# Exponentials taken bank by bank in the half steps with a short job, and the read of the shift one step behind its write

## The chip, the core and the metric

The kernel runs on one core of a Trainium2 chip. The metric is the device time of one execution in microseconds. Two runs of the kernel before took 1430.57 and 1433.09 us, the median is 1431.83 us.

## What is computed

A batch of 16 sequences of 512 rows and 128 columns goes through a layer norm and then, side by side, through relative-position attention (16 heads of 8 columns) and a feed-forward net with weights of +1 and -1; both are added to the input.

```python
pe = sinusoidal_pe(S, Dm)
xn = (x - mu) / jnp.sqrt(var + 1e-05) * ln_g + ln_b
q, k, v = (xn @ W + b for each of Wq, Wk, Wv).reshape(B, S, H, dh)
p = (pe @ Wp).reshape(S, H, dh)
content = jnp.einsum('bihd,bjhd->bhij', q + u_bias, k)
pos = _relative_shift(jnp.einsum('bihd,jhd->bhij', q + v_bias, p))
attn = jax.nn.softmax((content + pos) * scale, axis=-1)
head = jnp.einsum('bhij,bjhd->bihd', attn, v).reshape(B, S, Dm)
return head @ Wo + bo
...
x = x + attention(xn) + ffn(xn)      # ffn: three products with relu between
```

`_relative_shift` pads each row of 512 position scores with one zero and reads the padded block again with another row length.

## The kernel before, in words

A unit is one head of one sequence: 256 units, 16 in a batch. The order is written out by hand in half steps h; a unit enters every second half step, so a batch has 32 half steps, and "place 4" below is the half step with h mod 32 = 4. A job (a transposition, a projection, a layer of the net, an output) is attached to a half step by the tables `EARLY`, `FRONT`, `MIDDLE`, `BACK` and `END`, so that TensorE has each batch's other work spread between the attention of the units. Each engine runs its own loop over the same half steps, and semaphores hold them together.

In one half step TensorE does, in this order (the loop at L891): two position products (`positions`, L848, into both banks of `ps_pos`) interleaved with two content products (`content`, L860, into both banks of `ps_con`, six units behind); `turn` for half a unit k (L872: eight transposes of 128 x 128, four into each of the two banks of `ps_pt`); the job of the step; in every second half step the products with the values of two halves (`values`, L886, 32 small products).

- ScalarE: copies the positions out of both banks in one instruction of 1024 columns (L519), takes the Exp of both banks of `ps_pt` in one instruction (L533, `s_exp` counts it), then evacuates the job (`take_job`, such as L497 and L502).
- VectorE: per content block a sum with the shifted position scores and a row minimum (L692), then the subtraction of that minimum (L700); it also copies the values' sums (L685) and takes the jobs V, TO, WO and TY.
- SP issues all DMAs of the middle: in step n the write of unit n-1's position scores to `shift` in DRAM (L341, when they are copied out), then the read of a unit's shifted scores back into `sc_sb` (L351), which waits until that unit's write has landed and until the slot (one of six) was transposed (`s_pt`). `READ_LAG` says how many units the read stands behind the write in this queue. `pos_sb` has four slots; ScalarE's copy for unit u waits until the write of unit u-4 has landed.

`turn` of half k waits for the Exp of half k-1 (`s_exp`), since both use the same two banks, and, for the first half of a unit, for VectorE's subtraction of two half steps earlier (`s_sub`). Content waits until VectorE has read its bank (`s_ttr`); positions wait until ScalarE has copied theirs (`s_pe`).

Of the kernel before, what the change touches and what calls it, by code (L numbers as in the profile page):

```python
# [17 lines left out]
def attention_mlp(nc, x, consts, stack_w, wp, pe_t, k0, k1, k2, out):  # L18
# [10 lines left out]

    READ_LAG = 2
    CONTENT_LAG = 6
    TURN_H = 2 * CONTENT_LAG + 5
    VALUES_H = TURN_H + 1
# [9 lines left out]
    with ExitStack() as ctx:  # L45
# [121 lines left out]
        def wait(eng, s, n):  # L167
            if n > 0:
                eng.wait_ge(s, n)
# [34 lines left out]
        def parts(h):  # L204
            return AT.get(h, [])
# [73 lines left out]
        def pt_banks(k):  # L279
            return ps_pos if k >= TWO_PT and (k - TWO_PT) % 2 == 0 else ps_pt  # L280

        def pt_half(k):

            k = 2 * (k % (N_PT // 2))
            return pt_sb[:, k:k + 2, :]
# [25 lines left out]
        @block.sync  # L311
        def _(sp):
            def load_x(b):
                wait(sp, s_out, 16 * (b - N_X + 1))
                sp.dma_start(x_sb[:, b % N_X].rearrange("p t d -> p (t d)"), chunks(x[b].rearrange("s d -> (s d)"))) \
                  .then_inc(s_x[b % N_X], 16)

            load_x(0)
            sp.dma_start(wp_sb[:, :], wp).then_inc(s_wp, 16)
            sp.dma_start(pe_sb[:, :], pe_t).then_inc(s_enc, 16)  # L320
            sp.dma_start(wk, stack_w[:, GROUPS * P:2 * GROUPS * P]).then_inc(s_wk, 16)
            for dst, src in ((k0_u8, k0), (k1_u8, k1), (k2_u8, k2)):
                sp.dma_start(dst, src.rearrange("(a p) n -> p a n", p=P)).then_inc(s_wb, 16)
            load_x(1)
            load_x(2)

            for n in STEPS:
                it, slot = n // 16, n % 16
                if it >= 2 and slot == 2:
                    sp.wait_ge(s_jev, ev("TY", it - 2))  # L330
                    sp.dma_start(chunks(out[it - 2].rearrange("s d -> (s d)")),
                                 x_sb[:, (it - 2) % N_X].rearrange("p t d -> p (t d)")).then_inc(s_out, 16)
                if 1 <= it and it + 2 < B and slot == 5:
                    load_x(it + 2)
                u = unit(n, 1)
                if u is not None:
                    sp.wait_ge(s_pe, score_halves(2 * u + 3))
                    if u >= N_SHIFT:
                        v = u - N_SHIFT
                        sp.wait_ge(s_in[v % N_SC], 16 * (v // N_SC + 1))  # L340
                    sp.dma_start(chunks(shift[u % N_SHIFT]),  # L341
                                 pos_sb[:, u % N_POS].rearrange("p t c -> p (t c)")) \
                      .then_inc(s_out_w[u % N_POS], 16)
                v = unit(n, 1 + READ_LAG)
                if v is not None:
                    sp.wait_ge(s_out_w[v % N_POS], 16 * (v // N_POS + 1))
                    wait(sp, s_pt, 2 * (v - N_SC + 1))
                    if v == N_SC - 1:
                        sp.wait_ge(s_whl, 1)
                        sp.wait_ge(s_job, max(job(n, 0, GROUPS - 1) for n in ("PG", "QG")))  # L350
                    sp.dma_start(sc_sb[:, v % N_SC].rearrange("p t c -> p (t c)"),  # L351
                                 chunks(shift[v % N_SHIFT, S:S + S * S])) \
                      .then_inc(s_in[v % N_SC], 16)
            for k in range(2):
                sp.wait_ge(s_tail["x"], k + 1)
                sp.dma_start(chunks(out[B - 1].rearrange("s d -> (s d)"))[:, :, 2 * k * D:2 * (k + 1) * D],
                             x_sb[:, (B - 1) % N_X, 2 * k:2 * k + 2, :].rearrange("p t d -> p (t d)")) \
                  .then_inc(s_out, 16)
            sp.wait_ge(s_out, 16 * (B + 1))
# [90 lines left out]
        def _(act):  # L450
# [57 lines left out]
            for h in HALVES:  # L508
                todo = sorted(blocks(h, 0), key=lambda v: v[0] % N_POS)
                if todo:  # L510
                    act.wait_ge(s_pos, score_halves(h))
                    for u, t in todo:
                        if t == 0 and u >= N_POS:
                            act.wait_ge(s_out_w[u % N_POS], 16 * (u // N_POS))
                    to = [pos_sb[:, u % N_POS, t, 1:PITCH] for u, t in todo]
                    if len(to) == 2:
                        to = bass.AP(tensor=to[0].tensor, offset=to[0].offset,
                                     ap=[to[0].ap[0], [to[1].offset - to[0].offset, 2], [1, S]])
                        act.copy(to, ps_pos[:, :, :]).then_inc(s_pe, 1)  # L519
                    else:  # L520
                        act.copy(to[0], ps_pos[:, 0, :]).then_inc(s_pe, 1)
                if ACT_COPY * GROUP + GROUP - 1 in [k // 2 for k in valued(h - 1) if k % 2]:
                    k = ACT_COPY
                    act.wait_ge(s_av, 2 * GROUP * (k + 1))
                    act.wait_ge(s_job, job("TO", (k - 2) // GROUPS, (k - 2) % GROUPS))
                    act.copy(o_sb[:, k % 2, :, :], ps_av[:, :, :]).then_inc(s_oev, 1)
                for k in turned(h):
                    u, i = divmod(k, 2)
                    act.wait_ge(s_pt, k + 1)
                    if k == 0:  # L530
                        act.wait_ge(s_wf, 3)
                    wait(act, s_av, k - 2)
                    act.activation(pt_half(k), pt_banks(k)[:, :, :], ACT.Exp, scale=-1.0) \  # L533
                       .then_inc(s_exp, 1)
                for j in taken(h):
                    take_job(*j)
                for name, b, c in taken(h - 1):
                    if name == "TZ" and b > 0:
                        act.wait_ge(s_jev, ev("TZ", b))
                        raw = act_sb[:, ACTS[("TZ", b, 0)] % N_ACT, :]  # L540
                        act.copy(z_t[:, :].rearrange("d (a q t) -> d t q a", a=4, t=NT),
                                 raw.rearrange("d (t q a) -> d t q a", a=4, t=NT)).then_inc(s_zt, 1)
# [168 lines left out]
        def _(pe):  # L711
# [95 lines left out]
            def do_job(name, b, c, part, many):  # L807
                if (name, b, c) == ("TO", B - 1, GROUPS - 1):
                    keep(4)
                if name == "LAST":  # L810
                    pe.wait_ge(s_exp, 2 * UNITS)
                    last_rows(b)
                    return
                k, todo = job(name, b, c), job_parts(name, b, c)
                first, end = (0, len(todo)) if many == 1 else ((0, LONG), (LONG, len(todo)))[part]
                if part == 0 and (name, b, c) not in BANK:
                    wait(pe, s_jev, banked[0])
                    banked[0] = ev(name, b, c)
                if part == 0 and (name, b, c) in BANK:
                    if name == "PG" and c == 0:  # L820
                        warm(3)
                        pe.wait_ge(s_enc, 16)
                        pe.wait_ge(s_bias, 2)
                    if name == "PG" and c >= 2:
                        pe.wait_ge(s_ps, c - 1)
                    if name == "QG" and c == 0:
                        pe.wait_ge(s_wq, 16)
                        pe.wait_ge(s_jev, ev("TZ", 0))
                    if name == "QG" and c == 1:
                        pe.wait_ge(s_qs, 1)  # L830
                    if name == "KG":
                        pe.wait_ge(s_bias, 3)
                for i in range(first, end):
                    last = todo[i]()
                if end == len(todo):
                    last.then_inc(s_job, 1)
# [26 lines left out]
            def turn(u, i):  # L863
# [2 lines left out]
                k = 2 * u + i  # L866
                if k == TWO_PT:
                    pe.wait_ge(s_pe, score_halves(2 * UNITS + 1))
                wait(pe, s_exp, k - (k > TWO_PT))
                for j in (2 * i, 2 * i + 1):  # L870
                    for t in range(NT):
                        last = pe.transpose(pt_banks(k)[:, j % 2, t * P:(t + 1) * P],  # L872
                                            sc_sb[:, u % N_SC, t, j * P:(j + 1) * P], id_sb)
                last.then_inc(s_pt, 1)

            def values(u, i):
                b, h = u // H, u % H
                if i == 0:
                    if h == 0:
                        pe.wait_ge(s_jev, ev("V", b))  # L880
                    if h % 4 == 0:
                        wait(pe, s_oev, u // 4)
                pe.wait_ge(s_exp, 2 * u + i + 1)
                for j in (2 * i, 2 * i + 1):
                    for t in range(NT):
                        last = pe.matmul(ps_av[32 * t:32 * t + DH + 1, h % 4, :], v_sb[:, b % 2, j, h, :],  # L886
# [99 lines left out]
```

## Time and profile before

| | |
|---|---|
| median of two runs | 1431.83 us |
| the profiled execution | 1433.67 us, span 1431.9 us |
| TensorE matmul, share of the span | 99% |
| VectorE, ScalarE, GpSimd | 92%, 85%, 60% |
| granted TensorE clock | 0.998 on the mean |
| DMA | 550 MB, 384 GB/s on the mean |
| a write of the shift, issue to landing | 1026 KB, 9.0 us on the median, 256 of them |
| a read of the shift | 1024 KB, 10.9 us, 256 of them |

A busy TensorE is not TensorE at its best: the ends of its matmuls are modelled and cover waits. The distance between the starts of two instructions tells more. A wait for several semaphores is put down to the one that the profile saw last.

### The profile page before, as it was taken

Reading aid. Unit: us, or ns where it says so; the run is one execution under the profiler, and the core shown is the slowest. Engines: PE = TensorE matmul, PEld = TensorE weight load, DVE = VectorE, ACT = ScalarE, POOL = GpSimd, SP = SyncE. Lnnn points to the kernel's source line nnn. Section 1 sums busy time; section 2 is a strip of 40 time slices with the busy share of each in tenths; the row PEclk is TensorE's granted clock in tenths of the full one; section 3 lists DMA queues with packets and bytes.
Section 4 is the critical chain, followed back from the end, with each engine's and each line's share of the span. In section 5 each row is a group of like instructions: output and inputs, shape, how many; then the busy total and the mean of one; then the engine's idle time right before and its main releaser. Section 6 shows DMA issues by size and latency. Waiting matters only on the chain.

```text
span 1431.9 us, 42220 instructions
## 1 busy us (share of the span) xinstructions
PE 1411.5 (99%) x16170; PEld 999.7 (70%) x16170; DVE 1315.3 (92%) x3489; ACT 1210.8 (85%) x1365; POOL 864.3 (60%) x1321
## 2 busy tenths in 40 slices
PE   8999999999999999999999999999999999999998
PEld 4567777776777767677776776767777676777766
DVE  6799999999899998999999899998999999999986
ACT  5688988889888888988889898888988889888874
POOL 5665756758476565756758476575755667465400
PEclk9999999999999999999999999999999999999999
DMA  5999999999999999999999999999999999999992
GB/s 199 372 395 403 391 392 406 392 405 393 401 395 393 405 395 398 396 395 400 390 407 395 405 390 394 405 393 402 392 400 400 390 405 393 403 385 397 402 402 98
DMA packets 80872, 550.45 MB, mean 384 GB/s; under 512 B 9376, under 2 KB 10528, under 8 KB 15136
## 3 DMA queue, kind: packets, MB, share of 16 engines
q1 hardware_dynamic: 80240, 547.06, 97.2%
q8 instruction: 129, 2.11, 0.6%
q10 hardware_dynamic: 432, 0.69, 0.2%
q14 instruction: 71, 0.58, 0.1%
HBM read 274.57 MB, written 273.15 MB: 383 GB/s over the span
## 4 chain that ended last, share of the span: by engine, by line
PE 90%; DVE 6%; issue 2%; DMA 1%; ACT 1%; SPq 0%; ACTq 0%
PE ps_pt L872 33%; PE ps_av L886 18%; PE ps_pos L848 14%; PE ps_job L775 12%; PE ps_job L739 4%; DVE sc_sb L700 3%; DVE sc_sb L692 2%; PE ps_job L729 2%; PE ps_job L754 1%; PE ps_job L750 1%; PE ps_job L762 1%; PE ps_job L745 1%; PE ps_con L860 1%; DMA sc_sb<-shift 1%; PE ps_av L717 1%
## 5 line engine op out<-in xcount | busy, mean ns | idle before, releaser
L692 DVE CUSTOM_DVE_ANT_0 sc_sb<-ps_con,sc_sb 128x512 f32<-128x512 f32 x1024 | 663.1, 684 | 88.6 <-PE ps_con L860 75.7
L519 ACT COPY pos_sb<-ps_pos 128x1024 f32<-128x1024 f32 x510 | 518.8, 1017 | 176.0 <-PE ps_pos L848 174.2
L700 DVE TENSOR_SCALAR sc_sb<-sc_sb,nmax 128x512 f32<-128x512 f32 x1024 | 581.8, 600 | 0.1
L872 PE MATMUL ps_pt<-c_sb,sc_sb 128*128 128x128 f32 x4048 | 551.2, 279 | 9.7 <-DVE sc_sb L700 5.8
L533 ACT ACTIVATE pt_sb<-ps_pt 128x1024 f32<-128x1024 f32 x506 | 522.2, 1032 | 18.9 <-PE ps_pt L872 18.5
L872 PEld LDWEIGHTS ps_pt<-c_sb,sc_sb 128*128 128x128 f32 x4048 | 433.5, 141 | 136.4 <-issue 97.5
L886 PE MATMUL ps_av<-pt_sb,v_sb 128*9 128x128 f32 x8192 | 272.9, 273 | 0.1
L860 PE MATMUL ps_con<-k_stack,q_stack 26*128 26x512 f32 x1024 | 264.4, 496 | 1.6 <-DVE nmax L692 1.4
L423 POOL CAST h<-act_sb 128x256 fp32r<-128x256 f32 x256 | 99.1, 415 | 269.6 <-ACT act_sb L502 265.7
L848 PE MATMUL ps_pos<-p_stack,q_stack 26*128 26x512 f32 x1024 | 260.2, 496 | 1.3 <-ACT pos_sb L519 0.7
L886 PEld LDWEIGHTS ps_av<-pt_sb,v_sb 128*9 128x9 f32 x8192 | 197.6, 90 | 71.9 <-issue 71.4
L848 PEld LDWEIGHTS ps_pos<-p_stack,q_stack 26*128 26x128 f32 x1024 | 97.2, 181 | 176.1 <-issue 110.0
L426 POOL TENSOR_TENSOR h<-act_sb,h 128x256 fp32r<-128x256 f32 x256 | 193.4, 776 | 0.0
L775 PE MATMUL ps_job<-h,w 128*128 128x512 f32 x640 | 190.5, 419 | 0.0
L407 POOL TENSOR_TENSOR q_stack<-act_sb,c_sb 128x256 fp32r<-128x256 f32 x124 | 74.2, 619 | 145.2 <-ACT act_sb L497 145.2
L775 PEld LDWEIGHTS ps_job<-h,w 128*128 128x128 f32 x640 | 109.2, 191 | 15.7 <-issue 0.7
L407 POOL TENSOR_TENSOR k_stack<-act_sb,c_sb 128x256 fp32r<-128x256 f32 x126 | 77.5, 637 | 57.6 <-ACT act_sb L497 54.1
L411 POOL TENSOR_TENSOR q_stack<-act_sb,q_stack 128x256 fp32r<-128x256 f32 x124 | 111.4, 918 | 0.0
L411 POOL TENSOR_TENSOR k_stack<-act_sb,k_stack 128x256 fp32r<-128x256 f32 x126 | 107.9, 876 | 0.0
L860 PEld LDWEIGHTS ps_con<-k_stack,q_stack 26*128 26x128 f32 x1024 | 100.6, 182 | 6.8 <-DVE nmax L692 5.4
L502 ACT ACTIVATE act_sb<-ps_job,col 128x512 f32<-128x512 f32 x128 | 87.8, 686 | 0.5 <-PE ps_job L775 0.5
L692 DVE DVE_READ_ACCUMULATOR2_ANT nmax<- 128x1 f32 x1024 | 82.8, 81 | 0.0
(116 smaller groups left out, 1018.3 us busy)
## 6 DMA issues: line engine op xcount, KB each, us to landing
shift<-pos_sb SPq DMA_DIRECT2D x256, 1026.0 KB, 9.0
sc_sb<-shift SPq DMA_DIRECT2D x256, 1024.0 KB, 10.9
x_sb<-in_x SPq DMA_DIRECT2D x16, 256.0 KB, 11.2
out<-x_sb SPq DMA_DIRECT2D x15, 256.0 KB, 10.9
c_sb<-in_consts ACTq DMA_DIRECT2D x1, 288.0 KB, 6.8
sc_sb<-in_wp SPq DMA_DIRECT2D x1, 256.0 KB, 5.3
sc_sb<-in_stack_w ACTq DMA_DIRECT2D x1, 256.0 KB, 5.7
heads<-in_pe_t SPq DMA_DIRECT2D x1, 256.0 KB, 6.1
```

The source lines that it names most:

```text
L407: pool.tensor_tensor(dst[:, cut], src[:, cut], low.broadcast_to([P, S // len(CUTS)]), ALU.mult) \
L411: last = pool.tensor_tensor(dst[:, cut], src[:, cut], dst[:, cut].bitcast(F32), ALU.subtract)
L426: last = pool.tensor_tensor(dst[:, 1, cut], src[:, cut], dst[:, 0, cut].bitcast(F32), ALU.subtract)
L519: act.copy(to, ps_pos[:, :, :]).then_inc(s_pe, 1)
L533: act.activation(pt_half(k), pt_banks(k)[:, :, :], ACT.Exp, scale=-1.0) \
L692: dve.tensor_tensor_reduce(sc_sb[:, m % N_SC, t, :], ps_con[:, k, :], sc_sb[:, m % N_SC, t, :], -SCALE, 3.4e38, ALU.add, ALU.min, nmax[:, ...
L700: dve.tensor_scalar(sc_sb[:, m % N_SC, t, :], sc_sb[:, m % N_SC, t, :], nmax[:, m % N_SC, t:t + 1], None, ALU.subtract).then_inc(s_sub, 1)
L775: return pe.matmul(ps_job[:, :], lhs, src[:, a, hl, :], start=(a == 0 and hl == 0), stop=(a == len(before) - 1 and hl == 1))
L848: ins = pe.matmul(ps_pos[:, bank, :], QS[rows, g, t * P:(t + 1) * P], PS[rows, g, :], start=True, stop=True)
L860: pe.matmul(ps_con[:, bank, :], QS[rows, g, t * P:(t + 1) * P], KS[rows, g, :], start=True, stop=True).then_inc(s_con, 1)
L872: last = pe.transpose(pt_banks(k)[:, j % 2, t * P:(t + 1) * P], sc_sb[:, u % N_SC, t, j * P:(j + 1) * P], id_sb)
L886: last = pe.matmul(ps_av[32 * t:32 * t + DH + 1, h % 4, :], v_sb[:, b % 2, j, h, :], pt_half(2 * u + i)[:, j % 2, t * P:(t + 1) * P], star ...
```

## The change

The Exp of a half k goes bank by bank (two instructions of 512 columns) where k is odd and its half step holds nothing but jobs QG or TO, or no job; elsewhere it stays one instruction, and counts two on `s_exp`. `turn` waits for its two banks apart and counts `s_pt` for each. `READ_LAG` is 1, so the read of a unit stands behind the write of the next unit.

```diff
-    READ_LAG = 2
+    READ_LAG = 1
...
+        def bank_by_bank(k):
+
+            work = parts(k + TURN_H)
+            return k % 2 == 1 and 0 < k < SINGLE and all(j[0] in ("QG", "TO") for j in work)
...
-                    wait(sp, s_pt, 2 * (v - N_SC + 1))
+                    wait(sp, s_pt, NT * (v - N_SC + 1))
...
-                    act.wait_ge(s_pt, k + 1)
+                    act.wait_ge(s_pt, 2 * k + 2 - bank_by_bank(k))
...
-                    act.activation(pt_half(k), pt_banks(k)[:, :, :], ACT.Exp, scale=-1.0) \
-                       .then_inc(s_exp, 1)
+                    if bank_by_bank(k):
+                        act.activation(pt_half(k)[:, 0, :], pt_banks(k)[:, 0, :], ACT.Exp, scale=-1.0).then_inc(s_exp, 1)
+                        act.wait_ge(s_pt, 2 * k + 2)
+                        act.activation(pt_half(k)[:, 1, :], pt_banks(k)[:, 1, :], ACT.Exp, scale=-1.0).then_inc(s_exp, 1)
+                    else:
+                        act.activation(pt_half(k), pt_banks(k)[:, :, :], ACT.Exp, scale=-1.0).then_inc(s_exp, 2)
...
-                    pe.wait_ge(s_exp, 2 * UNITS)
+                    pe.wait_ge(s_exp, 4 * UNITS)
...
-                wait(pe, s_exp, k - (k > TWO_PT))
                 for j in (2 * i, 2 * i + 1):
+                    wait(pe, s_exp, 2 * (k - (k > TWO_PT)) - 1 + j % 2)
...
-                last.then_inc(s_pt, 1)
+                    last.then_inc(s_pt, 1)
...
-                pe.wait_ge(s_exp, 2 * u + i + 1)
+                pe.wait_ge(s_exp, 2 * (2 * u + i + 1))
```

SP's queue at the start of the program, before: writes (`shift<-pos_sb`) of units 0, 1 and 2, then a read (`sc_sb<-shift`) behind each; `s_pout` is the landing of a write, its number the slot of the unit that is read.

```order
L341 DMA shift<-pos_sb 32x4x2052 [waits s_pe] x3
L351 DMA sc_sb<-shift 128x1x2048 [waits s_pout0]
L341 DMA shift<-pos_sb 32x4x2052 [waits s_pe]
L351 DMA sc_sb<-shift 128x1x2048 [waits s_pout1]
L341 DMA shift<-pos_sb 32x4x2052 [waits s_pe]
L351 DMA sc_sb<-shift 128x1x2048 [waits s_pout2]
```

The same place of SP's queue in the change:

```order
L346 DMA shift<-pos_sb 32x4x2052 [waits s_pe] x2
L356 DMA sc_sb<-shift 128x1x2048 [waits s_pout0]
L346 DMA shift<-pos_sb 32x4x2052 [waits s_pe]
L356 DMA sc_sb<-shift 128x1x2048 [waits s_pout1]
L346 DMA shift<-pos_sb 32x4x2052 [waits s_pe]
L356 DMA sc_sb<-shift 128x1x2048 [waits s_pout2]
```

The read of unit 0 stands behind the write of unit 1 instead of that of unit 2, and so on for every unit.

ScalarE in places 4 and 5 of the second batch (half steps 36 and 37), before: copy of the positions, Exp, job QG, then the next half step's copy and Exp.

```order
L519 COPY pos_sb<-ps_pos 128x2x512 [waits s_pout2,s_pos]
L533 ACTIVATE pt_sb<-ps_pt 128x1024 [waits s_av,s_pt]
L497 ACTIVATE act_sb<-ps_job,c_sb 128x512 [waits s_hl,s_job]
L519 COPY pos_sb<-ps_pos 128x2x512 [waits s_pos]
L533 ACTIVATE pt_sb<-ps_pt 128x1024 [waits s_av,s_pt]
```

The same two half steps on ScalarE in the change:

```order
L524 COPY pos_sb<-ps_pos 128x2x512 [waits s_pout2,s_pos]
L539 ACTIVATE pt_sb<-ps_pt 128x512 [waits s_av,s_pt]
L541 ACTIVATE pt_sb<-ps_pt 128x512 [waits s_pt]
L502 ACTIVATE act_sb<-ps_job,c_sb 128x512 [waits s_hl,s_job]
L524 COPY pos_sb<-ps_pos 128x2x512 [waits s_pos]
L543 ACTIVATE pt_sb<-ps_pt 128x1024 [waits s_av,s_pt]
```

The Exp of half step 36 is two instructions; the rest keeps its order.

TensorE at the end of half step 36 and in half step 37, before: the job QG, positions and content, then the transposes of `turn` and the job TO.

```order
L729 MATMUL ps_job<-z_hl,wq_hl 128x512 x2
L848 MATMUL ps_pos<-p_stack,q_stack 128x512 [waits s_pe]
L860 MATMUL ps_con<-k_stack,q_stack 128x512 [waits s_ttr]
L848 MATMUL ps_pos<-p_stack,q_stack 128x512
L860 MATMUL ps_con<-k_stack,q_stack 128x512 [waits s_ttr]
L872 MATMUL ps_pt<-c_sb,sc_sb 128x128 [waits s_exp,s_sub]
L872 MATMUL ps_pt<-c_sb,sc_sb 128x128 x7
L754 MATMUL ps_job<-c_sb,o_sb 128x128 [waits s_oev,s_jev]
```

The same place on TensorE in the change:

```order
L738 MATMUL ps_job<-z_hl,wq_hl 128x512 x2
L857 MATMUL ps_pos<-p_stack,q_stack 128x512 [waits s_pe]
L869 MATMUL ps_con<-k_stack,q_stack 128x512 [waits s_ttr]
L857 MATMUL ps_pos<-p_stack,q_stack 128x512
L869 MATMUL ps_con<-k_stack,q_stack 128x512 [waits s_ttr]
L881 MATMUL ps_pt<-c_sb,sc_sb 128x128 [waits s_exp,s_sub]
L881 MATMUL ps_pt<-c_sb,sc_sb 128x128 x3
L881 MATMUL ps_pt<-c_sb,sc_sb 128x128 [waits s_exp]
L881 MATMUL ps_pt<-c_sb,sc_sb 128x128 x3
L763 MATMUL ps_job<-c_sb,o_sb 128x128 [waits s_oev,s_jev]
```

The wait for the Exp stands twice, ahead of the first and of the fifth transpose.

## Rows read from the trace of the kernel before

**Rows 1.** The page: packets of all DMAs; the chain that ended last, by engine.

```profile
DMA packets 80872, 550.45 MB, mean 384 GB/s; under 512 B 9376, under 2 KB 10528, under 8 KB 15136
...
PE 90%; DVE 6%; issue 2%; DMA 1%; ACT 1%; SPq 0%; ACTq 0%
```

**Rows 2.** Timeline of TensorE, places 1 and 5: start us, us, line, operation, idle before.

```profile
1044.62 0.50 PE L848 MATMUL ps_pos<-p_stack,q_stack 26*128 26x512 f32 x1
...
1045.98 0.60 PE L758 MATMUL ps_job<-c_sb,y_t 128*128 128x128 f32 x4
...
1055.47 0.49 PE L848 MATMUL ps_pos<-p_stack,q_stack 26*128 26x512 f32 x1
...
1056.05 1.06 PE L872 MATMUL ps_pt<-c_sb,sc_sb 128*128 128x128 f32 x8
1056.95 0.60 PE L754 MATMUL ps_job<-c_sb,o_sb 128*128 128x128 f32 x4
```

**Rows 3.** Timeline of ScalarE: the Exp of places 4 and 24.

```profile
1054.88 1.03 ACT L533 ACTIVATE pt_sb<-ps_pt 128x1024 f32<-128x1024 f32 x1
...
1109.20 1.02 ACT L533 ACTIVATE pt_sb<-ps_pt 128x1024 f32<-128x1024 f32 x1
```

**Rows 4.** Timeline of TensorE: transposes of place 25, second content of place 27.

```profile
1110.37 1.07 PE L872 MATMUL ps_pt<-c_sb,sc_sb 128*128 128x128 f32 x8 [0.34 <-DVE sc_sb L700]
...
1115.12 0.49 PE L860 MATMUL ps_con<-k_stack,q_stack 26*128 26x512 f32 x1
```

**Rows 5.** Chain in order of time, 30 to 60 us: start us, us, what.

```profile
33.20 11.04 DMA sc_sb<-shift
```

**Rows 6.** Timeline of TensorE, half steps 13 to 17 of the start.

```profile
38.97 0.49 PE L848 MATMUL ps_pos<-p_stack,q_stack 26*128 26x512 f32 x1
39.44 0.49 PE L860 MATMUL ps_con<-k_stack,q_stack 26*128 26x512 f32 x1
...
45.01 0.50 PE L860 MATMUL ps_con<-k_stack,q_stack 26*128 26x512 f32 x1 [0.41 <-DVE nmax L692]
...
47.59 0.79 PE L860 MATMUL ps_con<-k_stack,q_stack 26*128 26x512 f32 x1 [0.98 <-DVE nmax L692]
...
48.92 2.93 PE L775 MATMUL ps_job<-h,w 128*128 128x512 f32 x6
...
56.45 0.66 PE L762 MATMUL ps_job<-c_sb,x_sb 128*128 128x128 f32 x4 [1.20 <-ACT act_sb L502]
```

**Rows 7.** Stretches: length, busy of PE, PEld, DVE, ACT, POOL; granted clock, DMA share, GB/s.

```profile
46.00:50.00 4.00, 3.02 (x8) 1.71 (x8) 4.00 (x8) 1.02 (x1) 3.52 (x5) 0.65 1.01 297
```

**Rows 8.** Groups of ScalarE of 512 columns: busy us, mean ns, idle before.

```profile
L502 ACT ACTIVATE act_sb<-ps_job,col 128x512 f32<-128x512 f32 x128 | 87.8, 686 | 0.5 <-PE ps_job L775 0.5
...
L488 ACT COPY act_sb<-ps_job 128x512 f32<-128x512 f32 x16 | 9.7, 604 | 1.0 <-PE ps_job L762 1.0
```

**Rows 9.** Timeline of VectorE: its reductions at places 12, 24 and 26.

```profile
1075.22 0.69 DVE L692 CUSTOM_DVE_ANT_0 sc_sb<-ps_con,sc_sb 128x512 f32<-128x512 f32 x1 [0.82 <-PE ps_con L860]
...
1108.16 0.69 DVE L692 CUSTOM_DVE_ANT_0 sc_sb<-ps_con,sc_sb 128x512 f32<-128x512 f32 x1 [0.18 <-PE ps_con L860]
...
1114.37 0.69 DVE L692 CUSTOM_DVE_ANT_0 sc_sb<-ps_con,sc_sb 128x512 f32<-128x512 f32 x1
```

**Rows 10.** Timeline of TensorE near the end, behind a half step without a job.

```profile
1387.88 1.06 PE L872 MATMUL ps_pt<-c_sb,sc_sb 128*128 128x128 f32 x8 [0.22 <-ACT pt_sb L533]
```

**Rows 11.** Timeline of TensorE: products with the values, 32 and 16 in a row.

```profile
1046.51 1.06 PE L886 MATMUL ps_av<-pt_sb,v_sb 128*9 128x128 f32 x32
...
1402.66 0.62 PE L886 MATMUL ps_av<-pt_sb,v_sb 128*9 128x128 f32 x16
```

**Rows 12.** Timeline of SP: issues of the first three writes, merged.

```profile
20.32 8.43 SPq L341 DMA_DIRECT2D shift<-pos_sb  x3
```

**Rows 13.** DMA issues, 19 to 27 us and 540 to 570: count, KB, us to landing.

```profile
shift<-pos_sb SPq DMA_DIRECT2D x2, 1026.0 KB, 4.4
...
shift<-pos_sb SPq DMA_DIRECT2D x6, 1026.0 KB, 11.4
```

## The prediction, made before the change was run

> **What bounds the kernel now.** I read the page first, then the chain of waits, then stretches of the timeline engine by engine. On the page the chain that ended last is TensorE for 90% [rows 1]: the kernel is a row of half steps on TensorE, so only a TensorE wait that becomes shorter can save time. Such waits are hard to see, because matmul ends are modelled and the engine looks busy through them. They show as a distance between two starts. In half step 1 of a batch of the middle the job (four transposes) starts 1.36 us after the step's first matmul; in half step 5, with an equal job, 1.48 us [rows 2]. The 0.12 us sits ahead of the transposes of `turn`: the Exp of the half before ended at 1054.88 + 1.03 = 1055.91 [rows 3] and they start at 1056.05 [rows 2], 0.14 us later. The same 0.14 to 0.15 us lies between the Exp that ends at 1109.20 + 1.02 = 1110.22 [rows 3] and the transposes at 1110.37, which stood idle 0.34 us [rows 4]. The profile names VectorE's L700 there, but the subtraction that `turn` waits for belongs to two half steps earlier; Exp is what ended last. So in these steps the chain is: last transpose, Exp of 1024 columns, transposes of the next half. At the start another chain rules: a read of the shift, 11.04 us from issue to landing, ends at 44.24, VectorE takes it up, and TensorE's content matmul follows [rows 5, 6]; there TensorE also drops to the lower clock level, granted 0.65 on average from 46 to 50 us [rows 7].
>
> **Part 1, the Exp in two halves.** By the code 81 half steps change: 75 in places 4, 8, 14, 24 and 26 of a batch (jobs QG or TO) and six that have no job at all, two in the first batch and four at the end. The next half's first four transposes now wait for the first half of the Exp alone. A half Exp is not in this trace; its neighbours are ScalarE's copy of 512 columns, 604 ns, and its activation of 512 columns with a column as scale, 686 ns [rows 8]. I take 0.62, near the copy, since the Exp too has no column operand. The Exp cannot start earlier, since the copy of the positions holds ScalarE until then; but its first half ends 0.35 to 0.41 us before the 1.03 of the whole. That is more than the stall of 0.12 to 0.15 in steps 5, 9, 15 and as much as that of step 25. The second half ends about 0.1 to 0.2 later than the whole did, and is wanted four transposes later (eight take 1.06 [rows 2], so some 0.45), so it holds nothing.
>
> What of it reaches the end is decided by VectorE. In steps 4 to 16 it falls idle again and again (0.82 us before the reduction at 1075.22 [rows 9]), so TensorE may go faster: steps 5, 9 and 15 pay 0.12 each, 45 of them by the code: 45 x 0.12 = 5.4 us. From step 24 to 27 it does not: after 0.18 us of idle at 1108.16 it runs without a gap to the reduction that begins at 1114.37 and ends near 1115.05 [rows 9], and the second content matmul of step 27 starts at 1115.12, 0.15 late [rows 4], when that bank is free. Whatever step 25 saves is waited out there. I count steps 25 and 27 as nothing; if VectorE had room, they would give 0.36 + 0.14 in 15 batches, 7.5 us. The six steps without a job: behind the last one that is shown, TensorE waits for Exp, idle for 0.22 us [rows 10]; I count four of them at 0.2 to 0.4 each, 1.1 us, and two as held by VectorE.
>
> Cost: 81 more ScalarE instructions. Two halves overlap like any neighbours, so each pair takes about 0.1 to 0.2 us longer than one Exp; the job's evacuation and the next copy of positions move by that. That copy is wanted a whole half step later, over 1 us, and nothing else queues behind it: nothing, 81 x 0.15 = 12 us if ScalarE had been the bound. The Trainium skill speaks for the fixed part: "ScalarE: Activation LUTs", What ACT_TABLE_LOAD costs, gives 186 ns + 0.833 ns a column and 93 ns of overlap, which would make a split cost 93 ns, 7.5 us in all were ScalarE the bound; the rows of 512 columns agree to 10 ns for the copy.
>
> All 506 transposing turns (and the six in the other banks) also get a second wait and a second increment in their middle. `values` shows what that costs: a run of 16 products takes 0.62, one of 32 that has a satisfied wait and an increment in its middle 1.06 [rows 11]; four groups of four at 0.11 explain the difference. So nothing, at most 0.02 (the rows' rounding), 10 us over all.
>
> **Part 2, the read one step sooner.** SP's queue now holds, behind each write, the read of the unit before it, not of the one before that: 256 reads pass one write each, and the few loads of x and stores of out keep their places. At the start three writes go out between 20.32 and 28.75 and the first two land 4.4 us after issue [rows 12, 13]; the read of unit 1 was issued at 33.20 only because it stood behind the write of unit 3 [rows 5]. It can now go when write 1 has landed and write 2 is out, near 29.5: 3.7 us sooner, and one transfer (1.03 MB at 384 GB/s [rows 1], 2.7 us) earlier in the queue. It lands near 38 instead of 44.2, the next near 43 instead of 49. What it uncovers on TensorE: 0.47 before the content of step 13 (38.97 to 39.44); of the 0.9 up to 45.01 about 0.4, since the copy of positions paces that step too; 2.1 in step 16 (its first content at 47.59, the second 0.6 later); then the lower clock: six products in 2.93 us, about 1.5 to 1.7 at full clock, and about 0.9 of what follows up to the job at 56.45 [rows 6]. Sum 5.2. VectorE gives back some 0.8, as its reductions and subtractions of steps 14 to 17 are longer than these steps will be. I take 4.4, between 2.5 (reads land only 3 us sooner, the clock still falls) and 6.
>
> In the steady part the reads landed in time: TensorE's waits there are the Exp ones, so earlier reads give at most 0.3 us. What is late next is the write: from 540 to 570 us writes land after 11.4 us [rows 13], and SP now holds write u+2 until write u has landed and read u is issued. A unit takes 10.85 / 2 = 5.4 us (four steps from 1044.62 to 1055.47 [rows 2]), so the hold begins at about 10.3; a held write waits about 1 us. ScalarE wants the slot (one of four) some 12 us after the issue, four steps and a part later. I take nothing for it, bounds 0 to 6 us.
>
> **Sum.** 5.4 + 1.1 + 4.4 + 0.3 = 11.2 us off. The profiled execution took 1433.67 us (span 1431.9); the median shown is 1431.83, and with 11.2 off it is 1420.6.
>
> **Rivals.**
> - All five steps pay, because VectorE meets fewer slow subtractions or catches up: 7.5 us more, 1413. For it: 0.18 us of idle at step 24. Against: no gap for 7 us after that [rows 9].
> - The batches pay nothing: a stall moves from Exp to VectorE's content in steps 6 to 17 as in step 27, and only start and end are left: 1426. Against: VectorE's idle 0.8 us [rows 9].
> - The earlier reads do not land earlier, the engines being full, and the start keeps its stall: 1425. Against: the writes of the start land in 4.4 us, so the queue was empty [rows 13].
> - TensorE pays for the increment in the middle of each turn: 0.02 by the rounding of [rows 11], 10 us, 1430.5. "TensorE: Matmul & The Clock Gate", The cost: per-tile semaphore tail, of the Trainium skill says that increments serialize at 26.3 ns each; 506 of them would be 13.3 us and the kernel a little slower than now, 1434. The 1.06 us of the 32 products does not show it.
> - Slower than before: SP's queue. A read that waits for its write holds the next write. The deciding point is a landing time above 10.3 us over many units; the row of 540 to 570 has 11.4 [rows 13]. If the read now served ahead adds its 2.7 us to the next write, this one lands 14 us after issue, 2 after ScalarE wants the slot; over the 50 units of the slow stretch 0.4 us each is 20 us: 1440. Against: the same transfers pass the same engines in the same turn, so a full queue serves them no later.
>
> **Chances.** Forecast (1416 to 1425) 0.58; all five 0.10; batches nothing 0.12; reads nothing 0.08; increment 0.06; SP slower 0.06. The range 1411 to 1430 leaves out the last two and the far ends. About 2% (29 us) is what a measurement of this kernel can tell from no change; only SP's case at twice its price gets there above, nothing below: faster 0.02, same 0.95, slower 0.03.
>
> **What would show it.** Step 5: job 1.36 us after the step's start. Step 25: idle ahead of the transposes gone, but the second content of step 27 late by about 0.5. Exp halves near 0.62. Start: the content of step 13 and 15 without a wait, no stretch at the lower clock, step 18 near 53. Reads issued as soon as their write lands. Wrong if transposes of all turns grow beyond 1.09, if ScalarE's copies wait for writes, or if SP's writes come late.

## The result: 10% slower, and the profile after

The change takes 1578.26 us (median), against 1433.37 for the kernel before on the same chips; the ratio is 1.1015, with a 95% interval of 1.097 to 1.106. Forecast were 1420.6 us, 1430 at the most. All ratios below compare undisturbed executions of both kernels; further down `e_best` had three of those in six and `e_dve_less_exp` two, and the traces of these two are of disturbed executions, from which batches ahead of the disturbance are read.

The page of the profiled execution (1587.81 us, span 1586.0), first engines, then DMA packets, the chain by engine and line, and the issues of write and read:

```profile
PE 1445.1 (91%) x16170; PEld 1007.4 (64%) x16170; DVE 1343.2 (85%) x3489; ACT 1196.2 (75%) x1446; POOL 858.0 (54%) x1321
...
DMA packets 80874, 550.46 MB, mean 347 GB/s; under 512 B 9377, under 2 KB 10529, under 8 KB 15137
...
DMA 85%; PE 7%; ACT 5%; issue 1%; SPq 1%; DVE 0%; ACTq 0%; POOL 0%
...
shift<-pos_sb SPq DMA_DIRECT2D x256, 1026.0 KB, 11.3
sc_sb<-shift SPq DMA_DIRECT2D x256, 1024.0 KB, 9.3
```

[Rows 1] had TensorE for 90% of the chain; now it is DMA for 85%, by line nearly all of it the writes. A write takes 11.3 us to land where it took 9.0, a read 9.3 where it took 10.9: the two have changed places with their order in the queue, and the one that goes out second takes longer. The same bytes go through at 347 GB/s, not 384. The waits of the change (us in total, times, longest) say who stands behind it; the last row is SP's own:

```profile
ACT pos_sb L524 <- DMA shift<-pos_sb: 258.5, 188, 3.2
...
PEld ps_pos L857 <- ACT pos_sb L524: 186.3, 189, 3.0
...
PE ps_pos L857 <- ACT pos_sb L524: 82.5, 93, 2.4
```

```profile
SPq L356 <- DMA shift<-pos_sb: 1148.6, 255, 6.6
```

ScalarE waits 188 times for a slot of `pos_sb`, that is, for the write of four units earlier; the positions on TensorE wait for ScalarE. SP stands 1148.6 us in front of its reads. How that hangs together is seen in SP's timeline, first of the change (`L356` read, `L346` write, `L336` the store of `out`), then of the kernel before:

```profile
302.83 0.51 SPq L356 DMA_DIRECT2D sc_sb<-shift  x1
303.43 0.75 SPq L346 DMA_DIRECT2D shift<-pos_sb  x1
309.32 0.51 SPq L356 DMA_DIRECT2D sc_sb<-shift  x1
309.89 0.63 SPq L336 DMA_DIRECT2D out<-x_sb  x1
310.61 0.60 SPq L346 DMA_DIRECT2D shift<-pos_sb  x1
314.30 0.56 SPq L356 DMA_DIRECT2D sc_sb<-shift  x1
314.97 0.69 SPq L346 DMA_DIRECT2D shift<-pos_sb  x1
321.82 0.56 SPq L356 DMA_DIRECT2D sc_sb<-shift  x1
322.78 0.52 SPq L346 DMA_DIRECT2D shift<-pos_sb  x1
```

```profile
303.40 0.56 SPq L341 DMA_DIRECT2D shift<-pos_sb  x1
304.05 0.55 SPq L351 DMA_DIRECT2D sc_sb<-shift  x1
308.79 0.56 SPq L341 DMA_DIRECT2D shift<-pos_sb  x1
```

Before, a write goes out when its scores are copied, and a read right behind it. In the change a read goes out first, and the next write but one right behind that. The chain of the change in order of time gives the moments of landing (start, us, what), and ScalarE's timeline what follows from one of them:

```profile
298.49 10.82 DMA shift<-pos_sb
...
310.61 11.20 DMA shift<-pos_sb
...
322.78 10.73 DMA shift<-pos_sb
```

```profile
321.88 1.01 ACT L524 COPY pos_sb<-ps_pos 128x1024 f32<-128x1024 f32 x1 [2.98 <-DMA shift<-pos_sb]
```

The write of unit 47 (298.49) lands at 309.31. At 309.32 its read goes out, and at 310.61 the write of unit 49. That lands at 321.81; at 321.82 the read of unit 49 follows, and at 322.78 the write of unit 51. So this is a loop: a write's landing, the issue of its read, the next write but one. From the landing to that write it is 0.62 us on the median of all units (1.30 and 0.97 in the rows above, with the store of `out` in between in the first). The loop passes two units in 11.3 + 0.6 = 11.9 us, 5.95 a unit, where TensorE needs about 5.4. 256 x 0.55 = 141 us; measured are 145 between the medians. ScalarE's copy at 321.88 stood 2.98 us for the landing at 321.81.

### The profile page after: what moved, and what is told of

Its sections match the earlier page's. It is cut to its first block, busy times and chain, and to the rows that moved or that the text cites. A ratio compares the mean times of both kernels' runs of the same rounds, so it can differ in the third digit from the quotient of the medians.

```text
span 1586.0 us, 42303 instructions
## 1 busy us (share of the span) xinstructions
PE 1445.1 (91%) x16170; PEld 1007.4 (64%) x16170; DVE 1343.2 (85%) x3489; ACT 1196.2 (75%) x1446; POOL 858.0 (54%) x1321
## 4 chain that ended last, share of the span: by engine, by line
DMA 85%; PE 7%; ACT 5%; issue 1%; SPq 1%; DVE 0%; ACTq 0%; POOL 0%
DMA shift<-pos_sb 84%; ACT pos_sb L524 4%; PE ps_pt L881 2%; PE ps_av L895 1%; PE ps_pos L857 1%; ACT pt_sb L543 1%; DMA sc_sb<-shift 1%; PE ps_job L784 1%; PE ps_av L726 1%; SPq L356 0%; SPq L320 0%; PE ps_pos L881 0%; PE ps_job L759 0%; PE ps_con L751 0%; ACT act_sb L507 0%
## 5 line engine op out<-in xcount | busy, mean ns | idle before, releaser
L709 DVE TENSOR_SCALAR sc_sb<-sc_sb,nmax 128x512 f32<-128x512 f32 x1024 | 603.2, 621 | 0.1
L543 ACT ACTIVATE pt_sb<-ps_pt 128x1024 f32<-128x1024 f32 x425 | 441.2, 1038 | 34.1 <-issue 17.7
L895 PE MATMUL ps_av<-pt_sb,v_sb 128*9 128x128 f32 x8192 | 283.2, 280 | 0.2 <-ACT pt_sb L543 0.2
L895 PEld LDWEIGHTS ps_av<-pt_sb,v_sb 128*9 128x9 f32 x8192 | 201.4, 92 | 79.5 <-issue 74.9
L431 POOL TENSOR_TENSOR h<-act_sb,h 128x256 fp32r<-128x256 f32 x256 | 189.9, 763 | 0.0
L412 POOL TENSOR_TENSOR q_stack<-act_sb,c_sb 128x256 fp32r<-128x256 f32 x124 | 81.4, 677 | 180.1 <-ACT act_sb L502 180.1
L412 POOL TENSOR_TENSOR k_stack<-act_sb,c_sb 128x256 fp32r<-128x256 f32 x126 | 81.1, 664 | 109.0 <-ACT act_sb L502 107.6
L416 POOL TENSOR_TENSOR k_stack<-act_sb,k_stack 128x256 fp32r<-128x256 f32 x126 | 102.5, 833 | 0.0
L416 POOL TENSOR_TENSOR q_stack<-act_sb,q_stack 128x256 fp32r<-128x256 f32 x124 | 101.1, 834 | 0.0
## 6 DMA issues: line engine op xcount, KB each, us to landing
shift<-pos_sb SPq DMA_DIRECT2D x256, 1026.0 KB, 11.3
```

The source lines that it names most:

```text
L412: pool.tensor_tensor(dst[:, cut], src[:, cut], low.broadcast_to([P, S // len(CUTS)]), ALU.mult) \
L416: last = pool.tensor_tensor(dst[:, cut], src[:, cut], dst[:, cut].bitcast(F32), ALU.subtract)
L431: last = pool.tensor_tensor(dst[:, 1, cut], src[:, cut], dst[:, 0, cut].bitcast(F32), ALU.subtract)
L709: dve.tensor_scalar(sc_sb[:, m % N_SC, t, :], sc_sb[:, m % N_SC, t, :], nmax[:, m % N_SC, t:t + 1], None, ALU.subtract).then_inc(s_sub, 1)
```

## The experiments

**One part each.** `e_exp_only` is the change with

```diff
-    READ_LAG = 1
+    READ_LAG = 2
```

> The Exp and the transposes bank by bank as in the change, the read two units behind its write as before. Theory H (the read ahead of the next write makes the loop of 5.95 us a unit): about 1425 us, the write lands in 7 to 9 us, no copy of the positions waits for a write. Rival E (the split Exp and the waits in the middle of the turns cost the time): 1560 us or more.

Measured: ratio 1.001 (0.9972 to 1.0048), 1432.88 us.

`e_read_only` is the kernel before with the opposite edit alone.

> The kernel before with the read one unit behind its write and nothing else changed. H: 1575 to 1590 us, as the change, writes landing after 11.3 us. E: 1425 to 1435 us.

Measured: ratio 1.1055 (1.0964 to 1.1146), 1585.52 us. The loss is the read's alone, and E (the split Exp costs the time) falls. But the Exp part gave nothing, where the forecast had 6.5 us; that comes back below.

**The hold, or the order of the transfers?** `e_hold_only`, from the kernel before:

```diff
+                    if u >= 2:
+                        sp.wait_ge(s_out_w[(u - 2) % N_POS], 16 * ((u - 2) // N_POS + 1))
                     sp.dma_start(chunks(shift[u % N_SHIFT]),
```

> The kernel before, in which the write of a unit also waits until the write of two units earlier has landed; reads stay two units behind. If the hold alone made the loop: 1500 us or more. If the loop needs the read ahead of the write in the queue, so that the write lands after 11.3 us in place of some 7.5: the hold (it begins at a landing time of 10.8 us, two units) is met without a wait in most of the run, 1433 us, at most 20 us more in the stretch where writes land in 10 to 12 us.

Measured: ratio 0.9988 (0.9965 to 1.0012). Its writes land much like those of before. SP does stand at the hold (first row of its waits, 249 times), but behind that it still has to wait for ScalarE's copy (second row, 245 times), so the hold delays nearly no write:

```profile
shift<-pos_sb SPq DMA_DIRECT2D x256, 1026.0 KB, 9.3
```

```profile
SPq L342 <- DMA shift<-pos_sb: 661.2, 249, 4.9
SPq L343 <- ACT pos_sb L521: 358.9, 245, 13.5
```

`e_old_read`, from `e_read_only`:

```diff
-                        v = u - N_SHIFT
+                        v = u - N_SHIFT + 1
...
-                                 chunks(shift[v % N_SHIFT, S:S + S * S])) \
+                                 chunks(shift[max(v - 1, 0) % N_SHIFT, S:S + S * S])) \
```

> The read one unit behind its write as in the kernel with that edit alone, every wait for a landing kept, but each read fetches the block of the unit before its own, which was written one unit earlier (so the scores that are added are another unit's). Theory H (the order in the queue and the wait): unchanged, 1575 to 1590 us, with the packets of the reads as slow as in the change. Rival F (reading DRAM that was written a moment ago is slow, and that makes the transfers longer): packets fast again, 1440 us or less.

Measured: ratio 1.111 (1.1019 to 1.1202), writes after 11.3 us as in the change. The first edit keeps a block from being written over before it is read. In this kernel the blocks go through the queue in the same order as before the change: block u-1 is read between the writes of u+1 and u+2. Only the landing that SP waits for ahead of the read is that of a unit later. So neither the order of the blocks nor reading what was just written makes the loop; what is left is that the read goes out only when the last write but one has landed, with the next write behind it.

**Two queues.** `e_act_writes` takes the write out of SP's queue and puts it into ScalarE's, behind the Exp of half step 2u+3, from `e_read_only`:

```diff
+                if h % 2 == 1 and 0 <= (h - 3) // 2 < UNITS:
+                    u = (h - 3) // 2
+                    act.wait_ge(s_pe, score_halves(2 * u + 3))
...
+                    act.dma_start(chunks(shift[u % N_SHIFT]),
```

> The read waits for its own write as in the change, but the writes are issued by ScalarE, behind its Exp, so a waiting read in SP's queue holds no write. Theory H (the write held behind the waiting read makes the loop): the loop is gone, reads go out when their write lands, some 7 to 9 us after its issue, and no copy of the positions waits long for a write; 1435 to 1460 us, as an issue takes 0.5 to 0.75 us on SP and 256 of them (about 160 us) now stand on ScalarE, which is busy for 85% of the span before. Rival (a read that follows its write at once is served badly, wherever it waits): 1575 us or more.

Measured: ratio 1.0136 (1.0071 to 1.0201); the four executions took 1438.56 to 1458.00 us, and the trace is of the shortest. The page's row of its writes, and one stretch of the change and of this kernel (length; busy PE, PEld, DVE, ACT, POOL; clock, DMA share, GB/s):

```profile
shift<-pos_sb ACTq DMA_DIRECT2D x256, 1026.0 KB, 10.2
```

```profile
200.00:250.00 50.00, 45.74 (x517) 32.64 (x517) 40.58 (x107) 37.69 (x47) 23.93 (x36) 0.97 1.00 353
```

```profile
200.00:250.00 50.00, 49.51 (x601) 35.66 (x600) 46.45 (x129) 43.65 (x50) 29.65 (x49) 1.00 1.01 402
```

The loop is gone, though each read still goes out as its write lands. Writes land 1.2 us later than the 9.0 of before; that a read that goes early now moves ahead of a write that it stood behind would explain it, but was not tried apart. The DMA engines count as busy in both stretches, but move 402 GB/s here and 353 in the change. Why packets take longer in the loop is not settled; in the packet records of 200 to 400 us a read's 8 KB take 431 ns on the mean in the change, 328 before.

"DMA: Bandwidth & Descriptors", Issuing engines are not separate DMA queues, of the Trainium skill says that DMAs issued by several engines share the same 16 DMA engines, so that a second issuing engine only saves the time of issuing. Here it saved 8%: not bandwidth, but a wait in which the next transfer no longer stands.

`e_act_hold` adds the wait of `e_hold_only` ahead of ScalarE's write.

> As with the writes issued by ScalarE, but each write also waits until the write of two units earlier has landed, as it does behind a waiting read in the change. H (the hold of the write makes the loop, not the shared queue): writes land in 10 to 11.5 us, the hold binds from 10.8 us, and the time goes up towards the change, 1480 to 1580 us. Rival R (two queues are served side by side, and that alone is what cures it): 1455 us as without the hold.

Measured: ratio 1.0103 (1.0057 to 1.0149), writes after 10.1 us. H as written there falls: the hold does not bring the loop back, since landings mostly stay below the 10.8 us where it binds (all but 29 of 256). In SP's queue it binds 0.6 us earlier, as the read is issued in between.

`e_act_order` makes ScalarE's write wait, in place of that, until SP has issued the read of two units earlier:

```diff
+                    wait(act, s_sent, u - 1)
                     act.dma_start(chunks(shift[u % N_SHIFT]),
...
+                    sp.sem_inc(s_sent, 1)
```

> Writes issued by ScalarE, reads by SP, and each write now also waits until the read of two units earlier has been issued, which itself waits for its write to land: the same order of issues and the same waits as in the change, but in two DMA queues. If the order and the waits make the loop: 1560 us or more, writes landing after 11 us and more. If it needs the one queue, in which a write's packets stand behind the read's on every engine: 1440 to 1460 us, as with the two queues before.

Measured: ratio 1.0543 (1.052 to 1.0566), half of the loss. Neither expectation holds; writes land after 10.4 us. The waits show a share that the change does not have, ScalarE itself standing for SP's issue:

```profile
ACT act_sb L495 <- SPq L346: 39.6, 24, 3.5
ACT pos_sb L512 <- SPq L346: 36.5, 17, 3.2
```

These 76 us are about as much as its whole loss of 78; whether they are that loss was not tried. So how much of the loop needs the one queue stays open; that strict order with the waits in between costs much in two queues too is shown.

**Does it need a bad start, or long transfers?** `e_late` keeps the old distance up to unit 15:

```diff
+    LATE = 16
...
-                v = unit(n, 1 + READ_LAG)
-                if v is not None:
+                for v in (unit(n, 3), unit(n, 2)):
+                    if v is None or n - v != (3 if v < LATE else 2):
+                        continue
```

> The kernel before; reads stand two units behind their writes up to unit 15 and one unit behind from unit 16 on, when writes land in 7 to 8 us. If the loop comes from any state: writes land in 11.3 us from about unit 20 on, 1560 to 1585 us. If it has to be set off by a few late writes, as those of the start are (10 us and more by unit 4), and then holds itself: writes stay at 7 to 9 us up to the first late ones, and the time is between 1433 and 1560, by where in the run that is.

Measured: ratio 1.0984 (1.0934 to 1.1034). The issues of writes from 85 to 104 us, and from 108 to 145, behind the switch at 107.6:

```profile
shift<-pos_sb SPq DMA_DIRECT2D x4, 1026.0 KB, 7.8
```

```profile
shift<-pos_sb SPq DMA_DIRECT2D x6, 1026.0 KB, 10.9
```

So the loop does not need a bad start: it came within two units, from writes that landed in 7.8 us. `e_half` writes and reads half a block from unit 6 on (from `e_read_only`):

```diff
+                    w = NT * PITCH // (1 if u < N_SHIFT else 2)
...
+                    w = NT * S // (1 if v < N_SC else 2)
```

> The read one unit behind its write as in the change, the Exp whole, and from unit 6 on only half of each block is written and read (the rest of the scores is left over from earlier units). H (the loop is two units per landing time plus an issue, and slower than TensorE only above 10.2 us): landing 5 to 7 us, no copy waits for a write, 1428 to 1434 us. Rival (waiting in the queue costs whatever the length of a transfer): over 1500 us.

Measured: ratio 0.9994 (0.9984 to 1.0004). The page's issues of the halves:

```profile
shift<-pos_sb SPq DMA_DIRECT2D x250, 513.0 KB, 3.7
sc_sb<-shift SPq DMA_DIRECT2D x250, 512.0 KB, 3.9
```

A write that lands in 3.7 us holds nothing, and the same waits cost nothing.

**The start alone.** `e_start` and `e_start2` are the change with the read one unit behind for the first 4 or 2 units only (`READ_LAG` is 2 here):

```diff
+                v = unit(n, READ_LAG)
+                if v is None or v >= 4:
+                    v = unit(n, 1 + READ_LAG)
+                    if v is not None and v < 4:
+                        v = None
```

> The change, with the read one unit behind its write for units 0 to 3 alone, two units behind from unit 4 on. H: no loop, and the start keeps its gain: 1427 to 1431 us, 3 to 4 us under the kernel before (the step of half 18 began 2.7 us sooner in the change), as the batches gain nothing by the Exp. If the loop holds itself once set off at the start: 1560 us or more.

> As before, for units 0 and 1 alone: 1428 to 1432 us; the read of unit 2 then goes out behind the write of unit 4, so less of the start is gained, but fewer writes are held.

Measured: 1.0001 (0.9989 to 1.0013) and 1.0028 (1.0007 to 1.0048). The loop does not outlive its cause, but the gain of the start isn't there either. The first position product of half step 18, in the change, in the kernel before and in `e_dve_less` (further down), which does the same as the kernel before up to there:

```profile
54.78 0.49 PE L857 MATMUL ps_pos<-p_stack,q_stack 26*128 26x512 f32 x1
```

```profile
57.50 0.49 PE L848 MATMUL ps_pos<-p_stack,q_stack 26*128 26x512 f32 x1
```

```profile
55.23 0.49 PE L849 MATMUL ps_pos<-p_stack,q_stack 26*128 26x512 f32 x1
```

The last two differ by 2.3 us, nearly as much as the first two. With the old order the step begins between 55.22 (`e_late`) and 58.13 us (`e_exp_only`). All these traces have a stretch at the lower clock there, of varying length. The change has none, but `e_read_only`, with the same early reads, does (46 to 50 us of the change and of `e_read_only`; the granted clock is third from the end):

```profile
46.00:50.00 4.00, 3.25 (x14) 1.86 (x12) 4.00 (x11) 1.46 (x2) 3.92 (x6) 1.00 1.01 389
```

```profile
46.00:50.00 4.00, 3.53 (x15) 2.20 (x16) 3.48 (x9) 1.53 (x2) 3.92 (x6) 0.82 1.02 355
```

**The Exp, and VectorE.** In `e_exp_only` the steps do what was forecast. TensorE at place 5 of the same batch as [rows 2], and at place 11; then VectorE around place 11, and for comparison VectorE at place 11 before:

```profile
1056.32 0.49 PE L857 MATMUL ps_pos<-p_stack,q_stack 26*128 26x512 f32 x1
...
1057.69 0.60 PE L763 MATMUL ps_job<-c_sb,o_sb 128*128 128x128 f32 x4
...
1072.39 0.50 PE L857 MATMUL ps_pos<-p_stack,q_stack 26*128 26x512 f32 x1
...
1072.64 0.50 PE L869 MATMUL ps_con<-k_stack,q_stack 26*128 26x512 f32 x1
```

```profile
1073.29 0.68 DVE L701 CUSTOM_DVE_ANT_0 sc_sb<-ps_con,sc_sb 128x512 f32<-128x512 f32 x1
...
1076.09 0.69 DVE L701 CUSTOM_DVE_ANT_0 sc_sb<-ps_con,sc_sb 128x512 f32<-128x512 f32 x1 [0.70 <-PE ps_con L869]
```

```profile
1072.30 0.69 DVE L692 CUSTOM_DVE_ANT_0 sc_sb<-ps_con,sc_sb 128x512 f32<-128x512 f32 x1 [0.29 <-PE ps_con L860]
```

The job of place 5 starts 1.37 us into its step (1.48 before). But at place 11 the second content starts 0.25 us late: VectorE, which stood idle for 0.29 us there before, now runs through, and its bank is not free. On the median of the batches, from one step's first product to the next one's, steps 5, 9 and 15 are 0.12 us shorter each, 3 and 11 longer by 0.10 and 0.23; 25 is 0.23 shorter, 27 longer by 0.27. The other 25 steps are as long as before, to 0.02 us. The idle of 0.82 us in [rows 9] is at place 12, behind this, and is still there (0.70). To test it, VectorE's copies of the values' sums leave out three heads of four from the third copy on, in the kernel before (`e_dve_less`) and in `e_exp_only` (`e_dve_less_exp`):

```diff
-                    dve.tensor_copy(o_sb[:, k % 2, :, :], ps_av[:, :, :]).then_inc(s_oev, 1)
+                    some = slice(0, GROUP if k < 2 else 1)
+                    dve.tensor_copy(o_sb[:, k % 2, some, :], ps_av[:, some, :]).then_inc(s_oev, 1)
```

> The kernel before, in which VectorE's copies of the values' sums (63, from the third on) take 128 columns in place of 512, so the outputs miss three heads of four. This frees some 0.4 us of VectorE at places 2, 10 and 18 or 26, ahead of the places 3, 11 and 27 where the kernel with the split Exp gave its gain back. As the Exp stalls of steps 5, 9, 15 and 25 stay: 1425 to 1433 us, a batch 85.9 to 86.2 us, step 27 shorter by about 0.1.

> The same shorter copies (three heads of four missing) in the kernel with the bank by bank Exp and the read two units behind. Theory V (the split Exp takes its 0.12 us in steps 5, 9, 15 and 0.24 in step 25, and VectorE, gapless there, takes them back at 11, 3 and 27): now they stay, a batch is 0.4 to 0.6 us shorter than with the shorter copies alone, 6 to 9 us over the run. Rival (something else, such as the transfers, holds a batch at 86.2 us): no difference between the two.

Measured: 0.9996 (0.9945 to 1.0046) and 0.9943 (0.9913 to 0.9972). The starts of two batches, without and with the split Exp:

```profile
350.75 0.50 PE L849 MATMUL ps_pos<-p_stack,q_stack 26*128 26x512 f32 x1
...
436.87 0.50 PE L849 MATMUL ps_pos<-p_stack,q_stack 26*128 26x512 f32 x1
```

```profile
351.22 0.50 PE L858 MATMUL ps_pos<-p_stack,q_stack 26*128 26x512 f32 x1
...
436.74 0.50 PE L858 MATMUL ps_pos<-p_stack,q_stack 26*128 26x512 f32 x1
```

86.12 us against 85.52, and the batch ahead and the one behind agree with these to 0.02 us in both kernels: with room on VectorE the split pays 0.60 us a batch; without it, nothing. Steps 5, 9 and 15 now keep their 0.12 each, step 25 gives 0.23 and step 27 0.11; some others lose 0.01 to 0.03. `e_best` is a whole kernel that uses this: `e_exp_only`, with three of four copies a batch taken by ScalarE ahead of its copy of the positions.

```diff
+        def on_act(k):
+            return k == ACT_COPY or (k % 4 != 0 and 4 <= k < UNITS // GROUP - 4)
```

> The Exp bank by bank, the read two units behind, and three of a batch's four copies of the values' sums (those at places 2, 10 and 18, ahead of steps 3 and 11 that gave the gain back) taken by ScalarE, ahead of its copy of the positions, where it stood idle for 0.3 to 0.8 us; the fourth, at place 26, stays on VectorE. If VectorE is what took the gain back: a batch 85.8 to 85.9 us in place of 86.2, 1426 to 1428 us. If ScalarE's later Exp costs as much in turn: 1431 to 1436 us.

Measured: ratio 0.9969 (0.9955 to 0.9983), some 4 us under the kernel before, the only version with the whole computation that is under it by more than its interval. A batch takes 351.59 - 265.67 = 85.92 us:

```profile
265.67 0.50 PE L862 MATMUL ps_pos<-p_stack,q_stack 26*128 26x512 f32 x1
...
351.59 0.50 PE L862 MATMUL ps_pos<-p_stack,q_stack 26*128 26x512 f32 x1
```

## Why the prediction was wrong, point by point

- **The step that failed: "a held write waits about 1 us ... I take nothing for it, bounds 0 to 6 us".** It took the landing time as given and the hold as a delay beside it; what was put at nothing cost 145 us. The two make each other: the read that waits for a landing goes out just ahead of the next write but one, that write lands 11.3 us later, and the hold binds at about 10.2. The rival had the place and the deciding point (landings above 10.3 us) right, but two sentences made it too small. "Over the 50 units of the slow stretch": SP stands for a landing ahead of 255 of the 256 reads, since the loop makes the landing time that it needs. "The same transfers pass the same engines in the same turn, so a full queue serves them no later": `e_old_read` has the same blocks in the same turn and is 11% slower; what counts is when they are released. Why the write then takes 11.3 us, with longer packets, stays open. Without the hold, with the writes in a queue of their own, earlier reads went with writes that land 1.2 us later and a loss of 1.4% (`e_act_writes`).
- **"Steps 5, 9 and 15 pay 0.12 each", 5.4 us.** The steps pay it, the kernel does not. The step that failed is the reading that VectorE had room: the idle of 0.82 us was taken from behind the place where the gain is taken back, not from ahead of it. This is the rival "the batches pay nothing". That steps 25 and 27 cancel was right, and so was the size of 0.12. With VectorE relieved, 25 and 27 give 0.23 and 0.11 us, where the forecast had 0.36 + 0.14 for that case.
- **The half Exp, 0.62 us.** 603 ns, right:

```profile
L541 ACT ACTIVATE pt_sb<-ps_pt 128x512 f32<-128x512 f32 x81 | 48.9, 603 | 0.0
L539 ACT ACTIVATE pt_sb<-ps_pt 128x512 f32<-128x512 f32 x81 | 48.8, 603 | 0.9 <-PE ps_pt L881 0.7
```

- **The wait and the increment in the middle of each turn: nothing.** Right: `e_exp_only` has all 506, and the 25 steps of a batch in which neither the Exp nor VectorE's bank changes a wait are as long as before, to 0.02 us. "TensorE: Matmul & The Clock Gate", The cost: per-tile semaphore tail, of the Trainium skill would put 13.3 us on the 506 (an estimate, 26.3 ns each); no step shows it.
- **The start, 4.4 us.** Step 18 begins at 54.78, not near 53. The lower clock is gone there, as forecast, but that was one execution's: with the same reads it is back in `e_read_only`. The reads of units 1 and 2 go out at 31.06 and 38.32 (33.20 and 36.67 before), the first not at 29.5 and the second later than before: it now waits for a write that lands late itself. The term was sized from one execution, in a place that differs by up to 2.9 us between traces with the old order. In the whole time nothing of it is left that the runs can measure (`e_start`).
- **What would prove it wrong** was named: ScalarE's copies waiting for writes. It is the first row of the waits above.

## What to carry to other kernels

When a transfer waits for another's landing in a queue, ask what stands behind it, and whether what it releases makes that landing later: such a loop has a period of its own (landing plus issue, over the transfers in flight), to be compared with the pace of the compute before anything else. Idle time pays for a gain only where it stands between the place of the gain and the place where the engine is next waited for. And a term read from one stretch of one execution wants a second execution, above all near a change of clock.

## What was not expected of the hardware

The DMA engines count as fully busy both at 353 and at 402 GB/s in the same 50 us stretch, with transfers of the same sizes (the change and `e_act_writes`): the busy share does not show how much is left. And two kernels that do the same up to half step 18 (the one before and `e_dve_less`) reach it 2.3 us apart.
